# Last step and epilogue of an eight-batch attention and FFN kernel: a new order of work on four engines

## What was changed

Three things change in the last step and behind it; the steps before are as they were.

Order. On PE the attention tail of batch 6 moves ahead of older FFN work, `project_down(5)` moves from between the heads of batch 7 to both sides of `project_attn(7)` (one token tile on each side), only gate/up 1 of batch 6 stays ahead of `turn_pv(7)`, gate/up 2 goes between `turn_pv(7)` and `turn_attn(7)`, and `project_down(6)` goes behind the gate/ups of batch 7. All three `keep_warm` calls of the epilogue go. ACT and DVE follow in the same spirit: `copy_pv(6)` goes ahead of `exp` of head 2, `output(5)` and `output(6)` move behind `normalise_x1(7)` and behind the last `hide`, and `normalise_x1(6)` moves from POOL to DVE. `hidden` gets a second buffer by batch parity, and the banks of the FFNs change.

Down by chunk. `project_down_by_chunk` multiplies each chunk of batch 7 for both token tiles as soon as that chunk is hidden, into two banks.

y and store by tile. For batch 7, y and its store are made in two halves, one for each token tile.

```diff
-        hidden = sb("hidden", [P, CH, S], F32)
+        hidden = sb("hidden", [P, 2, CH, S], F32)
...
-            for b in range(B - 3, B):
+            for b in range(B - 3, LAST):
                 store(b)
-            sp.wait_ge(stored, 16 * B)
+            for t in range(TT):
+                sp.wait_ge(y_done, B + t)
+                sp.dma_start(out[:, LAST, t], y[:, LAST, t]).then_inc(stored, 16)
+            sp.wait_ge(stored, 16 * (B + 1))
...
+            def project_down_by_chunk(b, to):
+                for c in range(CH):
+                    pe.wait_ge(hidden_done, CH * b + c + 1)
+                    for t in range(TT):
+                        mm = pe.matmul(to[t][:, 0:P], hidden[:, b % 2, c, t * P:(t + 1) * P], wff[:, 2 * CH + c],
+                                       start=c == 0, stop=c == CH - 1)
+                        if c == CH - 1:
+                            mm.then_inc(down_done, 1)
...
             both(b, 2)
+            turn_pv(b - 1)
             project_down(b - 3, 0, ffn_bank)
             project_down(b - 3, 1, ffn_bank)
             both(b, 4)
-            turn_pv(b - 1)
+            turn_attn(b - 1)
             pe.wait_ge(max_done, HEADS * B)
             project_gate_up(b - 2, 0, max_bank[0])
             both(b, 6)
+            project_attn(b - 1)
             project_gate_up(b - 2, 1, max_bank[1])
-            turn_attn(b - 1)
...
             both(b, 12)
-            project_down(b - 2, 0, max_bank[0])
-            project_down(b - 2, 1, max_bank[0])
-            turn_xn2(b - 1)
+            times_v(b, 2)
             both(b, 14)
...
-            pe.wait_ge(y_done, b - 1)
-            project_down(b - 1, 0, max_bank[0])
-            project_down(b - 1, 1, max_bank[0])
+            project_down(b - 2, 0, prep_bank)
             project_attn(b)
-            keep_warm(44, pv_bank)
+            project_down(b - 2, 1, prep_bank)
+            pe.wait_ge(probs_ready, HEADS * B)
             turn_xn2(b)
-            keep_warm(6, pv_bank)
...
-            keep_warm(12, pv_bank)
-            project_down(b, 0, ffn_bank)
-            project_down(b, 1, ffn_bank)
+            pe.wait_ge(pv_copied, B)
+            project_down(b - 1, 0, pv_bank)
+            project_down(b - 1, 1, pv_bank)
+            project_down_by_chunk(b, (ffn_bank, max_bank[1]))
...
+            hide(b - 1, 2, ffn_bank)
+            normalise_x1(b)
+            output(b - 2, prep_bank)
             hide(b, 0, score_bank[0])
             hide(b, 1, score_bank[1])
-            hide(b, 2, max_bank[1])
-            output(b, ffn_bank)
+            hide(b, 2, max_bank[0])
+            output(b - 1, pv_bank)
+            for t in range(TT):
+                dve.wait_ge(down_done, B + t)
+                dve.scalar_tensor_tensor(out=y[:, b, t], in0=(ffn_bank, max_bank[1])[t][:, 0:D],
+                                         scalar=0.5 * WEIGHT_SCALE**3, in1=x1[:, b, t], op0=ALU.mult, op1=ALU.add)\
+                    .then_inc(y_done, 1)
```

More of the change, by code:

```diff
@@ L709, in _ @@
             copy_max_t(b, 1, prep_bank)
-            exp(b, 2)
-            exp(b, 3)
             copy_pv(b - 1)
-            exp(b, 4)
-            exp(b, 5)
+            for k in range(2, 6):
+                exp(b, k)
+            copy_attn_t(b - 1)
             gate_tanh(b - 2, 0, max_bank[0])
@@ L722, in _ @@
             gate_tanh(b - 2, 2, ffn_bank)
-            for k in range(10, 14):
+            exp(b, 10)
+            exp(b, 11)
+            copy_xn2_t(b - 1)
+            for k in range(12, 16):
                 exp(b, k)
[L725 to L728, removed]
+            gate_tanh(b - 1, 0, max_bank[0])
             copy_pv(b)
-            gate_tanh(b - 1, 1, ffn_bank)
-            gate_tanh(b - 1, 2, prep_bank)
+            gate_tanh(b - 1, 1, max_bank[1])
             copy_attn_t(b)
+            gate_tanh(b - 1, 2, ffn_bank)
             copy_xn2_t(b)
@@ L838, in output, with normalise_x1 @@
                     .then_inc(y_done, 1)
+            def normalise_x1(b):
+                dve.wait_ge(rstd2_done, b + 1)
+                dve.wait_ge(xn2_turned, b)
+                for t in range(TT):
+                    ins = dve.tensor_scalar(xn2[:, t], x1[:, b, t], moments2[:, t, 0:1], rstd2[:, t:t + 1],
+                                            ALU.subtract, ALU.mult)
+                ins.then_inc(xn2_done, 1)
             def fill_q(i):
@@ L917, in _ @@
             hide(b - 3, 2, ffn_bank)
-            output(b - 3, ffn_bank)
             reciprocals(b - 1)
             normalise(b - 1)
+            output(b - 3, ffn_bank)
             hide(b - 2, 0, max_bank[0])
-            hide(b - 2, 1, max_bank[1])
             residual(b - 1)
@@ L926, in _ @@
             eps_of_x1(b - 1)
+            hide(b - 2, 1, max_bank[1])
+            normalise_x1(b - 1)
             hide(b - 2, 2, ffn_bank)
-            output(b - 2, max_bank[0])
-            hide(b - 1, 0, max_bank[1])
-            hide(b - 1, 1, ffn_bank)
+            hide(b - 1, 0, max_bank[0])
             reciprocals(b)
             normalise(b)
-            hide(b - 1, 2, prep_bank)
+            hide(b - 1, 1, max_bank[1])
             residual(b)
@@ L1052, in _ @@
             root_of_x1(LAST - 1)
-            normalise_x1(LAST - 1)
             root_of_x1(LAST)
```

27 lines of the change are left out of this document (14 added, 13 removed).

## The computation

```python
def reference(x, ctx, mask, w_q, w_k, w_v, w_o, w_gate, w_up, w_down):
    ...
    x = x + xattn(layernorm(x), ctx, ctx, mask, w_q, w_k, w_v, w_o)   # softmax(QK^T/sqrt(8)) V, per head
    xn = layernorm(x)
    gate, up = xn @ wg.T, xn @ wu.T                                    # 256 x 384 each
    return x + (silu(gate) * up) @ wd.T
```

## The kernel as it stood

| what | us |
|---|---|
| median of 3 runs | 191.45 (189.88 to 256.48) |
| the profiled execution's own time | 189.59 |
| its span, first to last instruction | 187.8 |
| outside the span | 1.8 |
| busy in the span: PE, DVE, ACT, POOL | 168.6, 133.3, 107.2, 67.0 |
| mean granted clock of PE | 0.964 of full |

### One profiled run, no edit

The page is one execution under the profiler, slowest core; times in us unless marked ns, Lnnn a source line. Parts: engine busy times, 40 slices in busy tenths (PEclk is TensorE's granted clock), DMA queues, the critical chain, the costliest instruction groups (busy, mean ns, idle before and its releaser), DMA issues.

```text
span 187.8 us, 4293 instructions
## 1 busy us (share of the span) xinstructions
PE 168.6 (90%) x1636; PEld 105.9 (56%) x1636; DVE 133.3 (71%) x308; ACT 107.2 (57%) x226; POOL 67.0 (36%) x114
## 2 busy tenths in 40 slices
PE   5858998599996999999999999998999999997883
PEld 4648554254452556557656655754565466655863
DVE  6853897676799578968896886899689815425441
ACT  5432014657794488577867785777577577533030
POOL 6233605918427533950674085004100500310100
PEclk9996999659999699999999999999999999999999
DMA  4739797491096029405930870394000000000100
GB/s 147 261 97 183 210 179 231 134 185 24 8 245 94 3 63 213 68 0 155 173 47 12 232 133 0 93 212 67 3 30 2 3 2 28 5 28 0 31 2 28
DMA packets 17381, 17.06 MB, mean 91 GB/s; under 512 B 1520, under 2 KB 15984, under 8 KB 16688
## 3 DMA queue, kind: packets, MB, share of 16 engines
q1 hardware_dynamic: 16896, 16.12, 37.4%
q10 hardware_dynamic: 464, 0.67, 1.3%
HBM read 9.24 MB, written 7.34 MB: 88 GB/s over the span
## 4 chain that ended last, share of the span: by engine, by line
PE 54%; DVE 17%; issue 15%; POOL 6%; ACT 3%; DMA 2%; ACTq 1%; SPq 1%; POOLq 0%
PE pv_bank L336 12%; PE score_bank L276 9%; DVE neg_max L742 9%; PE pv_bank L403 5%; PE max_bank L293 4%; PE ffn_bank L389 4%; PE ffn_bank L377 3%; DMA ctx_all<-ctxT 2%; PE ffn_bank L380 2%; PE prep_bank L315 2%; PE prep_bank L307 2%; PE post_bank L365 2%; PE post_bank L352 2%; DVE stats L811 1%; PE prep_bank L311 1%
## 5 line engine op out<-in xcount | busy, mean ns | idle before, releaser
L742 DVE TENSOR_REDUCE neg_max<-max_bank 128x2 f32<-128x512 f32 x128 | 82.0, 685 | 17.9 <-PE max_bank L293 17.3
L566 ACT ACTIVATE probs<-score_bank 128x512 f32<-128x512 f32 x128 | 70.0, 597 | 20.7 <-PE score_bank L276 20.7
L293 PE MATMUL max_bank<-k_ops,q_ops 49*128 49x256 bf16 x256 | 44.0, 280 | 2.8 <-DVE neg_max L742 2.8
L276 PE MATMUL score_bank<-q_ops,k_ops 51*128 51x256 bf16 x256 | 43.7, 280 | 1.9 <-ACT probs L566 1.1
L336 PE MATMUL pv_bank<-probs,v_ops 128*32 128x256 f32 x512 | 35.2, 390 | 0.0
L276 PEld LDWEIGHTS score_bank<-q_ops,k_ops 51*128 51x128 bf16 x256 | 19.8, 95 | 22.1 <-ACT probs L566 9.9
L293 PEld LDWEIGHTS max_bank<-k_ops,q_ops 49*128 49x128 bf16 x256 | 17.4, 95 | 8.3 <-DVE neg_max L742 5.6
L990 POOL CAST max_parts<-neg_max 128x16 bf16<-128x16 f32 x14 | 2.8, 198 | 51.7 <-DVE neg_max L742 51.7
L336 PEld LDWEIGHTS pv_bank<-probs,v_ops 128*32 128x32 f32 x512 | 14.7, 110 | 11.2 <-issue 5.4
L403 PE MATMUL pv_bank<-ident_bf 128*128 128x128 bf16 x212 | 18.5, 242 | 1.9 <-POOL ident_bf L1020 1.9
L403 PEld LDWEIGHTS pv_bank<-ident_bf 128*128 128x128 bf16 x212 | 15.0, 110 | 5.9 <-issue 3.6
(11 more groups left out here) (117 smaller groups left out, 221.0 us busy)
## 6 DMA issues: line engine op xcount, KB each, us to landing
k_ops<-k_rows SPq DMA_DIRECT2D x7, 384.0 KB, 4.8
q_ops<-q_rows SPq DMA_DIRECT2D x7, 384.0 KB, 6.1
k_rows<-kq_parts SPq DMA_DIRECT2D x8, 192.0 KB, 2.1
q_rows<-kq_parts SPq DMA_DIRECT2D x8, 192.0 KB, 2.2
k_rows<-kq_parts SPq DMA_DIRECT2D x8, 128.0 KB, 2.1
q_rows<-kq_parts SPq DMA_DIRECT2D x8, 128.0 KB, 2.1
out<-y SPq DMA_DIRECT2D x8, 128.0 KB, 2.1
x_all<-x SPq DMA_DIRECT2D x1, 768.0 KB, 6.6
```

The source lines that it names most:

```text
L276: mm = pe.matmul(score_bank[k % 2][:, t * S:(t + 1) * S], rows(k_ops, b, ROWS)[:, k, t * P:(t + 1) * P], rows(q_ops, b, ROWS)[:, k, :], st ...
L293: mm = pe.matmul(max_bank[k % 2][:, t * S:(t + 1) * S], rows(q_ops, b, MAX_ROWS)[:, k, t * P:(t + 1) * P], rows(k_ops, b, MAX_ROWS)[:, k, ...
L566: act.activation(probs[:, k % RING].rearrange("p t s -> p (t s)"), score_bank[k % 2][:, :], ACT.Exp, scale=SCALE).then_inc(probs_ready, 1)
L742: dve.tensor_reduce(neg_max[:, b % 2, :, k], max_bank[k % 2][:, :].rearrange("p (t s) -> p t s", t=TT), AX.X, ALU.max, negate=True).then_i ...
```

## Measured

The kernel now needs 3.2% less time.

| | before | after |
|---|---|---|
| median of the runs compared first | 191.38 (189.88 to 256.48, 4 runs) | 186.81 (184.16 to 188.96, 4 runs) |
| ratio, with its 95% interval | | 0.968 (0.960 to 0.977): faster |
| median of the second comparison | 190.65 (187.10 to 191.73, 11 runs) | 186.15 (184.09 to 188.36, 6 runs) |
| ratio, with its 95% interval | | 0.980 (0.969 to 0.990): unclear at 2% |
| the profiled execution: time, span, mean granted clock | 189.59, 187.8, 0.964 | 188.65, 186.9, 0.945 |

The forecast was 187.3 and the first median is 186.81. The ratios compare the executions near each kernel's fastest, in the first comparison 184.16, 184.98 and 185.34 (a fifth run) against 189.88, 191.30 and 191.45, so they are not the ratios of the medians. These executions lie 6 us apart, and the last step shows only half of that.

The account below looks back on a forecast made before the run. PE bounds the kernel up to about 168 us, then one chain from engine to engine sets the end. Terms sum to -3.36 at full clock (186.2); the clock's +1.1 makes -2.3: 187.3, range 185.3 to 189.2.

Parts of the forecast that it names:

- A: Up to the last `times_v`: `project_down(5)` leaves the heads, -1.76, against a 0.40 stall at `turn_pv(6)`: -1.36.
- B: Last `times_v` to `turn_pv(7)`: one of two gate/ups stays and covers `copy_pv`, -0.86.
- C: `turn_pv(7)` to `turn_attn(7)`: the other gate/up fits into PE's wait for DVE, 0, at most +0.06.
- D: `turn_attn(7)` to `project_attn(7)`: 2.29 becomes 1.1, with `turn_attn` and half a down left there, -1.20.
- E: `project_attn(7)` to `turn_xn2(7)`: hiding batch 6's last chunk just fits DVE's gap while POOL works, +0.05.
- F: The last FFN up to its hidden chunks: the same, with the same clock.
- G: Last down and y: `project_down(6)` stands ahead, so down by chunk gains nothing from being split; half a y, -0.14.
- I: PE's clock: without dummies it falls around the gap ahead of `turn_xn2(7)`, some 2.8 us at the lower level, +1.1.
- H: The last store: second half issued behind the first on SP, no shorter landing, +0.15 (bounds -0.3 and +0.5).
- rival of the jam: Batch 6's tail jams the last step: PE waits another 0.45 at three places, 188.7 with fallen clock; chance 0.10.
- rival that the clock holds: PE's clock does not fall at the gap ahead of `turn_xn2(7)`: 186.2; chance 0.26.
- rival that the clock stays down to the end: PE's clock falls from 174.8 on and stays low, 5.7 of work become 11.4: 191.9; chance 0.07.

Follow-up runs that it names:

- e1: Changed kernel with 36 dummy matmuls in the gap ahead of the last batch's `turn_xn2` and 6 behind it: median 185.27, ratio 0.974, unclear at 2%.
- e6: Changed kernel with down of batch 5 back between heads 12/13 and 14/15 of batch 7: 187.03, a single execution.
- e7: Changed kernel with the last batch's down line by line in one bank, y and store whole: 185.84, a single execution.
- e5: The changed kernel itself, measured once more against the kernel before: median 186.15, ratio 0.980, unclear at 2%.
- e2: Changed kernel with down of batch 6 moved into the gap, its last chunk's tanh and hide earlier: median 183.28, ratio 0.971, faster.
- e3: Kernel before without the epilogue's 62 dummy matmuls: median 193.55 against 189.13 for the kernel before.

## Review

### Why the prediction was right, and where its terms were off

| step | predicted | measured | |
|---|---|---|---|
| A, up to the last `times_v` | -1.36 | -1.76 | 17.95 to 16.19 |
| B, to `turn_pv(7)` | -0.86 | -0.86 | 2.83 to 1.97 |
| C, to `turn_attn(7)` | 0 | 0 | 1.51 both |
| D, to `project_attn(7)` | -1.20 | -1.35 | 2.29 to 0.94 |
| E, to `turn_xn2(7)` | +0.05 | +0.13 | 3.57 to 3.70 |
| F, from `turn_xn2(7)` to the first gate/up | 0 | -0.13 | 1.01 to 0.88 |
| G, first gate/up to y, at full clock | -0.14 | -0.42 | 6.28 to 5.86 (e1) |
| I, the clock | +1.1 | +1.45 | 5.86 to 7.31 |
| H, the store | +0.15 | +0.03 | 2.37 to 2.40 |
| sum | -2.3 | -2.91 | |

The mechanism was right in its main parts, and the forecast's own case came true: the chain is shortened at three links, a gap of 2.35 (forecast: some 2.3) opens ahead of `turn_xn2(7)`, and the clock falls behind it. These sizes and reasons were off.

*A.* Two terms were mis-sized. "A stall of 0.4" at `turn_pv(6)` was 0.26: PE would have been there 0.54 behind the start of heads 2 and 3, at 154.53, and came at 154.79, 0.05 behind the copy instead of the 0.15 that I had set. And what left the stream was more than 1.76. These rows of before stand on both sides of `project_down(5)` at 163.27:

```profile
162.44 0.61 PE L276 MATMUL score_bank<-q_ops,k_ops 51*128 51x256 bf16 x4
...
164.97 0.44 PE L372 MATMUL post_bank<-ident,xn 128*128 128x128 f32 x2
```

The heads ahead of it take 0.83 until it starts, where a pair elsewhere takes 0.54, and it takes 1.70 until the next operation: 1.99 in all. Less the stall of 0.26 that is 1.73, nearly the whole of A; where the same down waits for nothing, it costs 1.52 (e6). The rival of the jam is out: PE's timeline shows no other wait in the stream.

*D, E, F.* D shrank by 1.35 and not 1.20, since `turn_attn` and half a down take 0.27 and 0.67 from start to start (171.67, 171.94, 172.61), less than the 0.44 and 0.77 that I had set less some overlap. E and F are off by 0.08 and 0.13 in opposite senses, which no run explains. The 0.84 of DVE that E calls a gap held `output(6)` before (0.42 from 176.56); the change moves it away, so the hide fits: it ends at 175.54, when POOL's root ends too (175.53). B and D are read from the rows; no run puts their old work back alone.

*G.* The 1.53 for six matmuls was read from their start to the next operation of another kind. Back to back they take 1.34 (181.33 to 182.67; in e1 176.98 to 178.32), that is 0.22 each, and the rest comes with the scores on both sides: it is 1.44 where transposes stand ahead and only scores behind (155.28 to 156.72). Two of them stand in G, so it was set 0.38 too dear; gate/ups and y together were 0.1 dearer than set. The sentence "gains nothing from being split" fell too, in e7: the whole line-by-line down waits for the last chunk, which is done 0.17 later than down(6) (179.55 against 178.04 + 1.34 = 179.38), and then for a whole y.

*I.* I took +1.1, between +0.5 for a stretch that half falls on idle time and +1.4 for one that all costs. PE was still at 1.00 through the gap and at 0.50 through 2.91 us of gate/ups, all of which set the end: +1.45. The rows that I compared for the price, 1.22 and 0.59, are not alike, since the first matmul of a run is the longer one: 1.22 against 0.70, and behind it 1.06 against 0.59. From start to start a gate or an up takes 0.85 instead of 0.43, so one half of the time, as set, is right. The rival that the clock holds is refuted twice, by after and by e5; with the gap filled it holds (e1, e2), and the end comes 1.45 sooner. The rival that the clock stays down to the end did not happen here; e3, without the dummies of before, came nearest to it.

*H.* I saw no reason for a shorter landing, but the halves land 1.7 us after their issue, a whole y 2.0. Against that, the second half is issued some 0.4 behind the first (0.81 for the two). That is the source line of the split store, then of the whole ones, in after, in ns and us; it answers to the earlier trace rows:

```profile
L267 SPq DMA_DIRECT2D out<-y x2: 333/382/430, 184.3 to 184.7; - x2
...
DMA to landing us min/median/max: 1.7/1.7/1.8
...
L213 SPq DMA_DIRECT2D out<-y x7: 332/359/449, 91.5 to 183.3; - x7
...
DMA to landing us min/median/max: 1.9/2.0/2.4
```

The rule of the Trainium skill (Perfetto Trace Analysis, DMA Optimizations), that a split may let the whole complete sooner where the DMA engines are idle, does not show here: 2.40 against 2.37.

*The chances, and the time itself.* The chance of 0.70 was for within 2%; the first comparison says faster by more, and the interval of the second, 0.969 to 0.990, reaches both. What fell short is the base. I worked from one profiled execution, 189.59, and let plain runs lie 0.3 to 0.9 above it, although my own rows had up to 1.9. The medians of before came out at 191.38, 190.65 and, over 18 runs, 189.13, against which 187.3 is 2.1%, 1.8% and 1.0% faster. The part ahead of the last step varies by as much as the change is worth, and decides on which side of 2% a comparison falls.

For the same reason one of my own signs of being wrong came true: the last `times_v` starts at 168.19, later than 167, and `turn_xn2(7)` at 176.31 instead of 174.8. The whole step is 2.01 late; counted from the start that it had before, the two stand at 166.18 and 174.30. The signs should have been counted from the first score matmul.

That 186.81 lies so close to 187.3 is in part luck. It is the middle of four executions, two near 184.6 and two near 188.8, and in the sum a gain at full clock of 4.36 instead of 3.36 is set against a fall that cost 0.35 more than forecast.

### What to carry to other kernels

Work taken out of a dependency chain leaves a hole, and on PE the hole has a price of its own: here 1.45 of the 4.36 us that the new order saved at full clock went to the clock behind a gap of 2.35 us. So fill the hole with the next work that is ready, as e2 does with a down that otherwise stands on the path, and with dummies only if there is none. And take a duration for a sum from rows in the same surroundings: "to the next operation" holds the changeover as well.

### What was not expected of the hardware

The fall lasted 2.9 us in after, behind a gap of 2.35, and 6.6 us in e3, behind one of 2.96, although PE was busy without a pause for the last 3.00 of these 6.6; its price was 1.45 in one and 2.86 in the other. The length of the gap alone does not set that. In e6 it was 3.02, and there the fall was as short as in after:

```profile
178.28 0.73 PE L383 MATMUL score_bank<-xn_t,wff 128*128 128x256 f32 x2
...
178.84 0.59 PE L380 MATMUL max_bank<-xn_t,wff 128*128 128x256 f32 x2
```

From the first gate/up to down(6) it takes 4.16 us there (175.55 to 179.71), 4.14 in after, 4.03 in e5 and 4.36 in e7, against 2.69 at full clock (e1). So behind gaps of 2.35 to 3.02 the same order paid 1.3 to 1.7.

In the gap itself the granted clock still read 1.00 and 0.97, so the low level met the work and not the idle time. In e7 the gap was 2.35 as in after, but there the first gate/up still ran at full speed (0.70 and 0.61 for its two lines) and the second was the first to be slow, 1.04 and 1.06. This is the first slow row:

```profile
174.65 1.04 PE L377 MATMUL score_bank<-xn_t,wff 128*128 128x256 f32 x2
```

The gap told that the clock falls, and not at which matmul.
